# Second layer of a recurrent kernel: B ahead of the fills in three units, and the expert bias added by GpSimd

## The chip, the cores and the metric

The kernel runs on one core of a Trainium2 chip. The metric is the time of one execution on the device in microseconds (us). Each core has a TensorE (PE in the profile, with its weight loads as PEld), a VectorE (DVE), a ScalarE (ACT), a GpSimd (POOL) and a SyncE (SP), which here only issues DMAs. Each engine runs its own instructions strictly in the order of the program and waits for the others through semaphores.

## The reference

Two layers work on 8 sequences of 1024 tokens with 128 features. Each layer computes x + s * silu(f): s is a selective state-space recurrence and f a mixture of experts, both of the layer-normed x. In both layers the recurrence has 256 channels with 16 states each:

```
h = exp(d_t * A) * h + (d_t * x_t) * B_t
y_t = sum over the states of h * C_t
```

The second layer's mixture sends each token to one of 8 experts:

```
mask = (top_idx == e)
h = relu(x @ w1[e] + b1[e])
y = h @ w2[e] + b2[e]
out = out + mask * y
```

The change concerns b2[e] and the order of work around it.

## The kernel before

**Bodies and units.** The program is a row of bodies. Body n (0 to 15) runs the recurrence of one sequence of one layer: bodies 0 to 7 are the first layer, 8 to 15 the second. A body has 32 units: 2 halves of the channels (128 partitions each) times 16 states, each on a tile of 128x1024 (channels x time). Beside its own recurrence a body prepares the next sequence (the "front": norm, convolution, projections, step sizes), finishes the one before it (the "back": output projection, gating, residual), and in bodies 8 to 15 runs the expert blocks of its own sequence.

**One unit k** goes through the engines in this order:

- ACT makes the decay exp(d * A) three units ahead (`act_core`, L918).
- PE broadcasts row B of the state over the partitions into one of two PSUM tiles, for unit k+1, as soon as the scan of unit k-1 has freed that tile (`pe_b`, L884).
- DVE multiplies it by u = d * x in place ("u x B", `dve_inject`, L935), then does what the fronts and backs want of DVE in that unit (`dve_side` of unit k-1), then scans over time (`dve_scan`, L943).
- POOL multiplies the scan by row C, broadcast from DRAM by SP (`pool_core`, L950: the "product"). There are two scan tiles, so DVE may not scan unit k+2 before product k is done. DVE waits for this ahead of u x B, or, in the units listed in `POOL_BEHIND` (0, 1, 2, 4 to 7, 12 to 15, 23, 26, 28, 30), ahead of the scan.
- PE transposes and adds the products over the states, two units later (`pe_y`, L902).

**The fills.** All other work of PE (fronts, backs, expert blocks) writes into two PSUM banks, side_ps, in turn; each piece is a "fill", which ACT or DVE then takes out and frees. `FRONT` and `BACK` give the unit and the bank of each fill. In bodies 7 to 15 (plan 1) all front and back fills use bank 1 and all block fills bank 0. The front of the second layer has, among others, z1 at unit 14, z2 and z3 at 17 and 18, the step-size fills dt00, dt01, dt10, dt11 at 16, 19, 23 and 25, and the projections proj0 and proj1 at 20 and 22; the back has out0 at 13 and out1 at 15. In each unit PE does, in program order: the block fill, the other fills, B of the next unit, and the transposes of y. Two hand-written sets change that: in units in `AFTER_B` the fills of fronts and backs come after B, and in units in `BLOCKS_AFTER_B` the block fill does.

**The expert blocks.** The tokens of a sequence are sorted by expert, by scatter DMAs that POOL issues in units 9 to 12 of the body before (two a unit, L433); results are gathered by DMAs in units 1 to 4 of the body after. There are 15 blocks of 128 tokens. At unit 2i the fill YT{i} transposes block i and does the second product of block i-1; at unit 2i+1 the fill H{i} does the first product of block i. Names: H0 to H14, YT0 to YT15. The second product adds the bias b2 as one more matrix product, of a row of 128 ones with the bias row (L382); on PE each float32 product is two passes:

```
mm = pe.matmul(bank[:, 0:DM], ones_row[:, :], expert[n % 2][0:1, 2 * FF + FB:2 * FF + FB + DM],
               start=False, stop=True)
```

The expert's loaded tile holds b2 on all 128 partitions (`np.broadcast_to` in `kernel`). ACT takes YT{i} out: the transposed block (L402) and y of the block before (L404); ACT takes H{i} out with its relu (L409).

**SP's queue.** In each unit SP first issues the load of C three units ahead, which waits for the product of unit k-1 (L871). In even units `sp_blocks` (L357 on) waits until ACT has taken YT{i}, stores y of block i-1 (L362), and loads the rows of block i+1 (L353) and, after reading the expert's number into a register, that expert's weights (L355).

**ACT's order.** In each unit ACT does the block's part, the back's, the front's, and then, in units 12 and 19 (`act_silu`), all Silus at once, with a table load before and after, and last the decay of unit k+3.

**POOL's order.** In each unit: product, back (residual add of 128x1024 at unit 22, L1051), u for the second half (unit 1, L960), the softplus adds of the front (L966, L969), scatters or gathers. At units 22 and 26 ACT's exponential (L618) waits for a softplus add L966, and DVE's maximum (L825) for that exponential.

Of the kernel before, what the change touches and what calls it, by code (L numbers as in the profile page):

```python
# [21 lines left out]
ALU = mybir.AluOpType  # L22
# [36 lines left out]
def build(nc, T, out):  # L59
    ctx = ExitStack()  # L60
    with ctx:
# [24 lines left out]
        ones_row = sb("ones_row", [1, P])  # L86
# [101 lines left out]
        slots_ready, experts_ready = sem("slots_ready"), sem("experts_ready")  # L188
        zeroed, scattered, gathered = sem("zeroed"), sem("scattered"), sem("gathered")
# [45 lines left out]
        AFTER_B = [{13, 15, 17, 19, 21, 23, 25}, {3, 8, 14, 16}]  # L235
        BLOCKS_AFTER_B = {14, 20, 21}
# [111 lines left out]
        def sp_load_block(sp, B, s, par, i):  # L348
            j = i % 2

            if i == 0:
                sp.wait_ge(scattered, 16 * TILES * (s + 1))
            sp.dma_start(block_x[j][:, :], T[f"sorted_x{par}"][i * P:(i + 1) * P, :]).then_inc(block_in[j], 16)  # L353
            e = sp.value_load(block_expert[par][0:1, i:i + 1], min_val=0, max_val=E1 - 1)
# [3 lines left out]
        def sp_blocks(sp, B, s, par, k):  # L358
            i = k // 2
            if k % 2 == 0 and 1 <= i <= BLOCKS:  # L360
                taken(sp, B, f"YT{i}")
                sp.dma_start(T[f"sorted_y{par}"][(i - 1) * P:i * P, :], block_y[(i - 1) % 2][:, :])\  # L362
                    .then_inc(block_out[(i - 1) % 2], 16)
            if k % 2 == 0 and i + 1 < BLOCKS:
                sp_load_block(sp, B, s, par, i + 1)

        def pe_blocks(pe, B, s, k):
            i = k // 2
            if k % 2 == 0 and i <= BLOCKS:
# [7 lines left out]
                if i >= 1:  # L377
                    n = i - 1
                    for m in range(FB):
                        pe.matmul(bank[:, 0:DM], hidden[n % 2][:, m * P:(m + 1) * P],  # L380
                                  expert[n % 2][:, FF + m * DM:FF + (m + 1) * DM], start=(m == 0), stop=False)
                    mm = pe.matmul(bank[:, 0:DM], ones_row[:, :], expert[n % 2][0:1, 2 * FF + FB:2 * FF + FB + DM],  # L382
                                   start=False, stop=True)
# [10 lines left out]
        def act_blocks(act, B, s, k):  # L394
# [11 lines left out]
            if k % 2 == 1 and i < BLOCKS:  # L406
# [4 lines left out]
                a.then_inc(done, 1)  # L411

# [35 lines left out]
        def sp_front(sp, B, layer, s, g, q, k):  # L448
# [4 lines left out]
            if layer == 1 and k == UNITS - 1:  # L453
                sp_load_block(sp, B, s, q, 0)
# [670 lines left out]
        def _(pe):  # L1125
# [36 lines left out]
            def body(g, like):  # L1162
                for k in range(UNITS):
# [9 lines left out]
                    pe_b(pe, g, k, like % 2)  # L1173
                    if layer_at(like) == 1 and k in BLOCKS_AFTER_B:
                        pe_blocks(pe, (g, like), g - SEQS, k)
                    if late:
                        pe_side(pe, g, like, k)
# [58 lines left out]
        def _(dve):  # L1236
# [18 lines left out]
            def dve_prepare(dve, k):  # L1255

                if k == 4:
# [11 lines left out]
                    link(dve.memset(ones_row[:, :], 1.0))  # L1269
# [69 lines left out]
        def _(pool):  # L1339
            def body(g, like):  # L1340
                for k in range(UNITS):
                    front = g + 1 - SEQS if layer_at(like + 1) == 1 else None
                    back = g - 1 - SEQS if layer_at(like - 1) == 1 else None
                    pool_waits(pool, front, back, k)
                    if 0 <= like < 2 * SEQS:
# [17 lines left out]
PREP_GAIN = PREP_PLAIN + CH + 2 + 4 + CH + CH  # L1363
# [70 lines left out]
```

## Time and profile before

| | us |
|---|---|
| median of 3 runs | 2486.25 |
| lowest and highest run | 2480.49, 2496.74 |
| the profiled execution | 2480.78 |
| span of its instructions | 2478.9 |

The span runs from the first to the last instruction that the profiler recorded; 1.9 us of the execution lie around it. The profile gives busy time by engine, groups of equal instructions by line, who waited for whom, and each instruction in order of time. Body 10 lies at about 1533 to 1689 us, body 12 at about 1850 to 2008.

### The profile page before, as it was taken

What the parts mean: (1) busy time and instruction counts of PE and PEld (TensorE: products, weight loads), DVE (VectorE), ACT (ScalarE), POOL (GpSimd) and SP (SyncE); (2) the same over time, 40 slices, a digit from 0 to 9 for tenths busy, and PEclk for the clock granted to TensorE, in tenths of its full rate; (3) what the DMA queues carried; (4) which work ended last, traced back from release to release, by engine and by line L of the source; (5) the groups of instructions that cost most, each with busy time, mean ns of one, the idle gap of its engine ahead of it and who ended that gap; (6) DMA issues with size and microseconds to landing.
All of it is one profiled execution on the core that took longest, in us unless ns stands there. A gap on an engine that the chain in (4) does not pass through costs nothing.

```text
span 2478.9 us, 33920 instructions
## 1 busy us (share of the span) xinstructions
PE 1983.5 (80%) x10936; PEld 1438.4 (58%) x10936; DVE 2249.2 (91%) x2395; ACT 1388.4 (56%) x2258; POOL 1567.6 (63%) x740
## 2 busy tenths in 40 slices
PE   6787868878787878868698896978979879698685
PEld 3455646555554656555466665656756666576574
DVE  3599999999999999999989989999899898988996
ACT  3555555646555555636457475574755746657452
POOL 0356656666666666667666676766667676666755
PEclk9897989989797989889699897998879989789787
DMA  1333434434333434433466665665556656556573
GB/s 42 110 133 118 149 121 142 138 114 146 128 137 119 145 121 143 138 126 134 152 201 196 195 202 188 195 202 190 194 174 198 210 177 199 179 191 209 180 239 119
DMA packets 189110, 396.16 MB, mean 160 GB/s; under 512 B 20800, under 2 KB 105088, under 8 KB 188928
## 3 DMA queue, kind: packets, MB, share of 16 engines
q1 hardware_dynamic: 182880, 384.63, 47.8%
q0 software_dynamic: 4096, 8.40, 1.1%
q8 instruction: 94, 1.54, 0.3%
q10 hardware_dynamic: 1952, 0.87, 0.1%
q14 instruction: 88, 0.72, 0.1%
HBM read 370.36 MB, written 23.46 MB: 159 GB/s over the span
## 4 chain that ended last, share of the span: by engine, by line
issue 30%; POOL 26%; PE 21%; DVE 17%; DMA 2%; ACT 2%; POOLq 1%; DVEq 0%; SPq 0%; ACTq 0%
POOL weighted L950 19%; DVE hs L943 6%; DVE b_ps L935 5%; PE y_ps L902 4%; PE side_ps L493 4%; PE b_ps L884 2%; POOL g_tok L438 2%; DMA block_x<-sorted_x 2%; POOL sp_t L966 2%; PE side_ps L380 1%; POOL sorted_x L433 1%; PE side_ps L390 1%; PE side_ps L546 1%; PE side_ps L500 1%; PE side_ps L525 1%
## 5 line engine op out<-in xcount | busy, mean ns | idle before, releaser
L950 POOL TENSOR_TENSOR weighted<-hs,c_sb 128x1024 f32<-128x1024 f32 x512 | 1222.0, 2389 | 780.9 <-DVE hs L943 771.2
L943 DVE TENSOR_TENSOR_SCAN hs<-decay,b_ps 128x1024 f32<-128x1024 f32 x512 | 1168.4, 2282 | 33.6 <-POOL weighted L950 13.7
L935 DVE TENSOR_TENSOR b_ps<-u,b_ps 128x1024 f32<-128x1024 f32 x512 | 619.7, 1210 | 102.2 <-PE b_ps L884 94.4
L918 ACT ACTIVATE decay<-dt,A 128x1024 f32<-128x1024 f32 x512 | 585.3, 1146 | 76.8 <-DVE hs L943 76.3
L902 PE MATMUL y_ps<-ident,weighted 128*128 128x128 f32 x4096 | 620.4, 302 | 7.2 <-POOL weighted L950 7.2
L902 PEld LDWEIGHTS y_ps<-ident,weighted 128*128 128x128 f32 x4096 | 553.7, 158 | 99.4 <-issue 33.9
L884 PE MATMUL b_ps<-parts,spread 96*128 96x512 bf16 x1024 | 344.5, 421 | 225.0 <-DVE hs L943 224.9
L884 PEld LDWEIGHTS b_ps<-parts,spread 96*128 96x128 bf16 x1024 | 88.6, 104 | 372.9 <-DVE hs L943 263.0
L493 PE MATMUL side_ps<-xnT,conv_mm 128*128 128x512 f32 x512 | 243.4, 620 | 1.6 <-ACT xl L588 0.8
L588 ACT ACTIVATE xl<-side_ps,conv_b 128x512 f32<-128x512 f32 x64 | 44.0, 688 | 211.7 <-PE side_ps L493 211.7
L493 PEld LDWEIGHTS side_ps<-xnT,conv_mm 128*128 128x128 f32 x512 | 96.9, 199 | 105.9 <-issue 100.6
L390 PE MATMUL side_ps<-block_xT,expert 128*128 128x128 f32 x960 | 141.2, 295 | 12.9 <-ACT block_y L404 12.9
L402 ACT ACTIVATE block_xT<-side_ps 128x128 f32<-128x128 f32 x120 | 33.0, 275 | 194.2 <-PE side_ps L382 136.1
L390 PEld LDWEIGHTS side_ps<-block_xT,expert 128*128 128x128 f32 x960 | 131.1, 212 | 17.0 <-ACT block_y L404 9.3
L376 PE MATMUL side_ps<-ident,block_x 128*128 128x128 f32 x120 | 38.0, 317 | 74.2 <-DMA block_x<-sorted_x 47.6
L409 ACT ACTIVATE values<-side_ps,expert 128x128 f32<-128x128 f32 x224 | 63.6, 366 | 54.0 <-PE side_ps L390 53.7
L409 ACT ACTIVATE keys<-side_ps,expert 128x128 f32<-128x128 f32 x256 | 72.2, 363 | 30.2 <-PE side_ps L390 29.3
L533 PE MATMUL side_ps<-proj_rows,dt_w 64*128 64x512 f32 x64 | 42.6, 750 | 55.0 <-DVE expert L689 55.0
L966 POOL TENSOR_TENSOR sp_t<-sp_t,x_tok 128x1024 f32<-128x1024 f32 x16 | 38.1, 2378 | 76.0 <-ACT sp_t L625 76.0
L380 PE MATMUL side_ps<-expert,keys 128*128 128x128 f32 x512 | 82.2, 314 | 3.0 <-ACT keys L409 3.0
L546 PE MATMUL side_ps<-keys,xnT 128*128 128x512 f32 x128 | 79.1, 703 | 5.4 <-ACT dt L613 3.1
L561 PEld LDWEIGHTS side_ps<-values,expert 128*128 128x128 f32 x512 | 73.2, 206 | 15.0 <-issue 4.2
(168 smaller groups left out, 2745.4 us busy)
## 6 DMA issues: line engine op xcount, KB each, us to landing
c_sb<-c_rows SPq DMA_DIRECT2D x512, 512.0 KB, 3.8
expert<-in_experts SPq DMA_DIRECT2D x120, 578.0 KB, 4.7
block_x<-sorted_x SPq DMA_DIRECT2D x120, 64.0 KB, 3.5
sorted_y<-block_y SPq DMA_DIRECT2D x120, 64.0 KB, 3.6
x_tok<-in_x SPq DMA_DIRECT2D x8, 512.0 KB, 4.5
x_back<-in_x SPq DMA_DIRECT2D x8, 512.0 KB, 5.8
x<-x_back SPq DMA_DIRECT2D x8, 512.0 KB, 3.4
x_tok<-x SPq DMA_DIRECT2D x8, 512.0 KB, 5.6
```

Source lines behind the costliest of these rows:

```text
L380: pe.matmul(bank[:, 0:DM], hidden[n % 2][:, m * P:(m + 1) * P], expert[n % 2][:, FF + m * DM:FF + (m + 1) * DM], start=(m == 0), stop=False)
L390: mm = pe.matmul(bank[:, m * P:(m + 1) * P], expert[i % 2][:, m * P:(m + 1) * P], block_xT[i % 2][:, :], start=True, stop=True)
L409: a = act.activation(hidden[i % 2][:, m * P:(m + 1) * P], bank[:, m * P:(m + 1) * P], ACT.Relu, bias=expert[i % 2][:, 2 * FF + m:2 * FF + ...
L493: mm = pe.matmul(bank[:, :], conv_mm[layer][:, c, tap, :], xnT[:, col:col + HALF], start=(tap == 0), stop=(tap == TAPS - 1))
L546: pe.matmul(bank[:, :], xnT[:, TAPS + j * P:TAPS + (j + 1) * P], keys[:, :], start=True, stop=True).then_inc(done, 1)
L884: mm = pe.matmul(b_ps[kb % 2][:, cols], spread[:, n, :], parts[side][:, cols], start=True, stop=True)
L902: mm = pe.matmul(y_ps[:, cols], weighted[kr % 4][:, cols], ident[:, :], is_transpose=True, start=(layer == 1 and n == 0 and j % 4 == 0), s ...
L918: act.activation(decay[ka % 4][:, :], dt[p if own else 1 - p][:, c, :], ACT.Exp, scale=A[layer][:, c, n:n + 1]).then_inc(decay_ready, 1)
L935: dve.tensor_tensor(b_ps[k % 2][:, :], u[:, c, :], b_ps[k % 2][:, :], ALU.mult).then_inc(inject_ready, 1)
L943: dve.tensor_tensor_scan(hs[k % 2][:, :], decay[k % 4][:, :], b_ps[k % 2][:, :], 0.0, ALU.mult, ALU.add)\
L950: pool.tensor_tensor(weighted[k % 4][:, :], hs[k % 2][:, :], c_sb[k % 4][:, :], ALU.mult)\
L966: pool.tensor_tensor(sp_t, sp_t, sp_a[c], ALU.add).then_inc(shifted, 1)
```

## The change

Three things are done.

1. In plan 1 the front and back fills of units 15 and 22 come after B, and the block fill of unit 15 too (unit 14's were after B already).
2. In units where both come after B, the front and back fills now come ahead of the block fill (unit 14: z1, then YT7; unit 15: out1, then H7).
3. The product of the row of ones with the bias goes from PE. POOL adds the bias to y in SBUF, 128x128, at the head of unit 2i, ahead of that unit's product, once ACT has taken YT{i}. SP's store of y waits for that add. SP's loads are split: the rows of block i+1 come ahead of the store, the expert's weights behind it.

The rest follows from these: the tile of ones and its memset are gone.

```diff
-        AFTER_B = [{13, 15, 17, 19, 21, 23, 25}, {3, 8, 14, 16}]
-        BLOCKS_AFTER_B = {14, 20, 21}
+        AFTER_B = [{13, 15, 17, 19, 21, 23, 25}, {3, 8, 14, 15, 16, 22}]
+        BLOCKS_AFTER_B = {14, 15, 20, 21}
...
-        def sp_load_block(sp, B, s, par, i):
+        def sp_load_rows(sp, B, s, par, i):
             j = i % 2
-
             if i == 0:
                 sp.wait_ge(scattered, 16 * TILES * (s + 1))
             sp.dma_start(block_x[j][:, :], T[f"sorted_x{par}"][i * P:(i + 1) * P, :]).then_inc(block_in[j], 16)
+
+        def sp_load_expert(sp, B, s, par, i):
+            j = i % 2
             e = sp.value_load(block_expert[par][0:1, i:i + 1], min_val=0, max_val=E1 - 1)
             sp.dma_start(expert[j][:, :], T["experts"][bass.ds(e, 1)].rearrange("a p n -> p (a n)"))\
                 .then_inc(expert_in[j], 16)
 
         def sp_blocks(sp, B, s, par, k):
             i = k // 2
+            if k % 2 == 0 and 1 <= i and i + 1 < BLOCKS:
+                taken(sp, B, f"YT{i}")
+                sp_load_rows(sp, B, s, par, i + 1)
+            if k == 0:
+                sp_load_rows(sp, B, s, par, 1)
             if k % 2 == 0 and 1 <= i <= BLOCKS:
-                taken(sp, B, f"YT{i}")
+                sp.wait_ge(bias_added, BLOCKS * s + i)
                 sp.dma_start(T[f"sorted_y{par}"][(i - 1) * P:i * P, :], block_y[(i - 1) % 2][:, :])\
                     .then_inc(block_out[(i - 1) % 2], 16)
             if k % 2 == 0 and i + 1 < BLOCKS:
-                sp_load_block(sp, B, s, par, i + 1)
+                sp_load_expert(sp, B, s, par, i + 1)
...
                     for m in range(FB):
-                        pe.matmul(bank[:, 0:DM], hidden[n % 2][:, m * P:(m + 1) * P],
-                                  expert[n % 2][:, FF + m * DM:FF + (m + 1) * DM], start=(m == 0), stop=False)
-                    mm = pe.matmul(bank[:, 0:DM], ones_row[:, :], expert[n % 2][0:1, 2 * FF + FB:2 * FF + FB + DM],
-                                   start=False, stop=True)
+                        mm = pe.matmul(bank[:, 0:DM], hidden[n % 2][:, m * P:(m + 1) * P],
+                                  expert[n % 2][:, FF + m * DM:FF + (m + 1) * DM], start=(m == 0), stop=(m == FB - 1))
                 mm.then_inc(done, 1)
...
+        def pool_blocks(pool, B, s, k):
+            i = k // 2
+            if k % 2 == 0 and 1 <= i <= BLOCKS:
+                n = (i - 1) % 2
+                taken(pool, B, f"YT{i}")
+                pool.tensor_tensor(block_y[n][:, :], block_y[n][:, :], expert[n][:, 2 * FF + FB:2 * FF + FB + DM], ALU.add)\
+                    .then_inc(bias_added, 1)
...
                     pe_b(pe, g, k, like % 2)
+                    if late:
+                        pe_side(pe, g, like, k)
                     if layer_at(like) == 1 and k in BLOCKS_AFTER_B:
                         pe_blocks(pe, (g, like), g - SEQS, k)
-                    if late:
-                        pe_side(pe, g, like, k)
...
                     pool_waits(pool, front, back, k)
+                    if layer_at(like) == 1:
+                        pool_blocks(pool, (g, like), g - SEQS, k)
                     if 0 <= like < 2 * SEQS:
                         pool_core(pool, g, k)
```

## Rows read from the trace of the kernel before

**Rows 1.** Busy us (share of the span) and instructions of each engine.

```profile
PE 1983.5 (80%) x10936; PEld 1438.4 (58%) x10936; DVE 2249.2 (91%) x2395; ACT 1388.4 (56%) x2258; POOL 1567.6 (63%) x740
```

**Rows 2.** Waits of DVE in bodies 8 to 15: total us, times, longest.

```profile
DVE b_ps L935 <- PE b_ps L884: 75.8, 62, 5.9
DVE hs L943 <- POOL weighted L950: 10.6, 11, 1.4
```

**Rows 3.** Groups by line: busy us, mean ns | idle before, releaser.

```profile
L950 POOL TENSOR_TENSOR weighted<-hs,c_sb 128x1024 f32<-128x1024 f32 x512 | 1222.0, 2389 | 780.9 <-DVE hs L943 771.2 <-issue 6.4 <-PE y_ps L902 1.2
...
L433 POOL DMA_INDIRECT sorted_x<-xn,slot_of x64 | 63.2, 988 | 15.0 <-issue 14.7 <-PE y_ps L902 0.3
...
L382 PE MATMUL side_ps<-expert,ones_row 1*128 1x128 f32 x240 | 62.7, 343 | 0.0
...
L825 DVE SCALAR_TENSOR_TENSOR sum_tok<-sum_tok,xn 128x1024 f32<-128x1024 f32 x16 | 39.3, 2455 | 3.0 <-ACT xn L618 3.0
...
L1421 POOL MEMSET const-float32-1.0<- 128x1 f32 x1 | 0.1, 104 | 0.0
```

**Rows 4.** Timeline of body 12, units 13 to 18: start, us, instruction [idle before, releaser].

```profile
1916.93 0.18 PEld L376 LDWEIGHTS side_ps<-ident,block_x 128*128 128x128 f32 x1 [2.41 <-DMA block_x<-sorted_x]
...
1918.57 7.11 POOL L950 TENSOR_TENSOR weighted<-hs,c_sb 128x1024 f32<-128x1024 f32 x3
...
1920.96 2.29 DVE L943 TENSOR_TENSOR_SCAN hs<-decay,b_ps 128x1024 f32<-128x1024 f32 x1 [1.40 <-POOL weighted L950]
...
1926.95 1.23 DVE L935 TENSOR_TENSOR b_ps<-u,b_ps 128x1024 f32<-128x1024 f32 x1 [3.70 <-PE b_ps L884]
...
1934.76 1.21 DVE L935 TENSOR_TENSOR b_ps<-u,b_ps 128x1024 f32<-128x1024 f32 x1
```

**Rows 5.** Timeline of body 10, units 15 to 18.

```profile
1604.62 2.29 DVE L943 TENSOR_TENSOR_SCAN hs<-decay,b_ps 128x1024 f32<-128x1024 f32 x1 [1.43 <-POOL weighted L950]
...
1607.37 1.23 DVE L935 TENSOR_TENSOR b_ps<-u,b_ps 128x1024 f32<-128x1024 f32 x1 [0.46 <-PE b_ps L884]
...
1608.86 0.33 PE L376 MATMUL side_ps<-ident,block_x 128*128 128x128 f32 x1 [0.75 <-DMA block_x<-sorted_x]
...
1615.95 1.23 DVE L935 TENSOR_TENSOR b_ps<-u,b_ps 128x1024 f32<-128x1024 f32 x1 [0.69 <-PE b_ps L884]
```

**Rows 6.** Stretches of bodies 12 and 10: length, busy us (count), granted clock, DMA.

```profile
1915.00:1928.00 13.00, 11.05 (x63) 9.96 (x63) 7.81 (x9) 7.01 (x15) 10.10 (x6) 0.74 0.73 241
...
1603.00:1611.00 8.00, 7.25 (x58) 6.34 (x57) 6.12 (x8) 4.26 (x9) 6.26 (x3) 1.00 0.72 227
```

**Rows 7.** Timeline of body 12, units 19 to 24.

```profile
1941.74 0.69 ACT L612 ACTIVATE x_tok<-side_ps,dt_bs 128x512 f32<-128x512 f32 x1 [0.58 <-PE side_ps L538]
...
1946.40 2.36 POOL L950 TENSOR_TENSOR weighted<-hs,c_sb 128x1024 f32<-128x1024 f32 x1 [1.24 <-DVE hs L943]
...
1949.76 1.23 DVE L935 TENSOR_TENSOR b_ps<-u,b_ps 128x1024 f32<-128x1024 f32 x1
1949.79 0.27 ACT L404 ACTIVATE block_y<-side_ps 128x128 f32<-128x128 f32 x1
...
1957.92 1.23 DVE L935 TENSOR_TENSOR b_ps<-u,b_ps 128x1024 f32<-128x1024 f32 x1 [2.58 <-PE b_ps L884]
...
1962.49 1.05 ACT L618 ACTIVATE x_tok<-sp_t 128x1024 f32<-128x1024 f32 x1
...
1965.74 1.21 DVE L825 SCALAR_TENSOR_TENSOR sp_e<-sp_e,x_tok 128x1024 f32<-128x1024 f32 x1
```

**Rows 8.** Timeline of body 12, units 6 and 7.

```profile
1878.28 0.33 PE L376 MATMUL side_ps<-ident,block_x 128*128 128x128 f32 x1 [0.42 <-DMA block_x<-sorted_x]
...
1884.09 1.23 DVE L935 TENSOR_TENSOR b_ps<-u,b_ps 128x1024 f32<-128x1024 f32 x1 [1.65 <-PE b_ps L884]
```

More of the change, by code:

```diff
@@ L85, in build @@
         diag_d = sb("diag_d", [P, CH, P])
-        ones_row = sb("ones_row", [1, P])
         out_w = [sb(f"out_w{l}", [P, CH, DM]) for l in range(2)]
@@ L188, in build @@
         slots_ready, experts_ready = sem("slots_ready"), sem("experts_ready")
+        bias_added = sem("bias_added")
         zeroed, scattered, gathered = sem("zeroed"), sem("scattered"), sem("gathered")
@@ L453, in sp_front @@
             if layer == 1 and k == UNITS - 1:
-                sp_load_block(sp, B, s, q, 0)
+                sp_load_rows(sp, B, s, q, 0)
+                sp_load_expert(sp, B, s, q, 0)
         def at(layer, k, names):
@@ L1268, in dve_prepare @@
                         link(dve.tensor_scalar(diag_d[:, c, :], ident[:, :], skip_d[:, c:c + 1], None, ALU.mult))
-                    link(dve.memset(ones_row[:, :], 1.0))
                     link(dve.memset(ones_e[:, :], 1.0))
@@ L1362 @@
 PREP_PLAIN = PREP_CONV + 2 + 1 + CH + 1 + CH
-PREP_GAIN = PREP_PLAIN + CH + 2 + 4 + CH + CH
+PREP_GAIN = PREP_PLAIN + CH + 1 + 4 + CH + CH
 PREP_ALL = PREP_GAIN + CH + 1 + CH
```

## The prediction, made before the change was run

> **What bounds the kernel now.** I read the busy table first: VectorE (DVE) is busy 91% of the span and GpSimd (POOL) 63% [rows 1], so a change on PE can pay only through the 9% in which DVE stands still. Then the list of waits, cut to bodies 8 to 15, the second layer: the products of u and B stand 75.8 us for the broadcast B of PE, the scans 10.6 us for the products of POOL [rows 2]. Then the timeline, body by body. The waits for B sit in few places. Product 16 stands 3.70 us for B in body 12 [rows 4] and 3.7 to 4.3 us in bodies 9, 11, 13 and 14, but only 0.46 us in body 10 [rows 5] and 0.7 in body 8. Product 23 stands 2.58 us [rows 7] and 2.2 to 5.9 us in all seven bodies 8 to 14. Product 7 stands 1.65 us [rows 8], 1.0 to 2.4 in the seven. What the POOL chain costs shows at unit 15: the scan stands 1.40 us for the product of unit 13 [rows 4], 1.1 to 1.4 in the seven. There POOL is busy without a gap from unit 9 on, because eight scatter instructions of 0.99 us [rows 3] lie between its products.
>
> **The price of the bias add.** The row of ones costs PE 62.7 us in 240 passes, two to a block [rows 3]: 0.52 us for each of 120 blocks, 0.48 at full clock. In its place POOL gets 120 adds of 128x128, which it has nowhere in this trace. The nearest POOL row is the product of 128x1024, 2389 ns [rows 3]: pro rata 0.30 us. The bounds are 0.1 us (a POOL memset of one column, 104 ns) and 0.99 us (the scatter instruction) [rows 3]; a gain below nothing is excluded, since POOL gives up no work. I take pro rata plus that 0.1 as fixed cost: d = 0.4 us.
> The Trainium skill (GPSIMD Engine Reference, "Performance versus the Vector engine") has a two-input add of 2048 elements at 4497 ns, which with the 2389 ns here for 1024 leaves, as an estimate, 0.28 us of fixed cost and 0.55 us for 128 elements. By that price the sum below would end some 2 us higher. No run here shows it yet.
>
> **Step A, unit 7.** B of 7 comes behind the block transpose with second product (YT3) and a convolution fill. YT3 loses 0.48 us on PE. It also waited 0.42 us for its rows [rows 8]; SP now asks for these rows before the store of y, one issue (0.37 us) earlier. PE arrives up to 0.9 us earlier; I count 0.5, as PE can meet the next wait. DVE goes on without a gap from there to scan 9, so this stays: 7 x -0.5 = -3.5 us.
>
> **Step B, units 10 to 15.** POOL has no gap here, and nothing hides the adds: those at units 10 and 12 lie ahead of product 13, for which scan 15 waits, so scan 15 comes 2d = 0.8 us later; the add at unit 14 puts d on product 14, for which u x B of unit 16 waits. ACT has written y in time for these three. 7 x +0.8 = +5.6 us. SP waits in unit 14 for product 13 before c and the next rows, so its queue moves with POOL, less the 0.37 us that the rows gain on the store. The expert's load stays behind the bias, as that add reads the buffer it fills; it is asked for some 1.3 us after the rows as before and is needed only three units on.
>
> **Step C, units 14 to 18.** Let S be the start of scan 15 (1920.96 in body 12, 1604.62 in body 10). u x B of unit 18 starts at S+13.8 in body 12 [rows 4] and S+11.3 in body 10 [rows 5]. The difference is PE's clock: the mean granted is 0.74 of full in the one stretch, so half of it at the lower level, 1.2 GHz, and 1.00 in the other [rows 6]. In both PE stood 2.41 us [rows 4] for the rows of block 7 in unit 14; afterwards the clock fell in five bodies of seven. In the new order B of 16 goes out ahead of out1 and H7, as soon as scan 14 has ended, and z1 goes ahead of YT7, into the stall (it can start once out0 has been taken by DVE, about 0.9 us before the rows land), so PE idles less there. At full clock I then get: u x B of 16 at S+2.4+d (product 14), out1's 1.1 us on DVE behind it, scan 16 ends S+7.1+d, and with 3.45 us a unit u x B of 18 starts S+10.9. B of 17 stands behind YT8, whose rows landed at S+4.2 in body 10 [rows 5] and now some 0.4 earlier: B of 17 is there by S+6, in time. B of 18 was S+11.0 in body 10, 0.9 earlier now (rows and one bias). So the unit-15 fills moved behind B cost nothing by unit 18. Gain: 13.8 to 14.3 less 10.9, some 3.1 us, in five bodies (-15.5), 0.5 in bodies 8 and 10 (-1.0).
>
> **Step D, units 20 to 24.** Here a wait is added that has no cover. POOL's add of block 9 stands at the head of unit 20, ahead of product 20, and waits until ACT has written y. ACT does that only at 1949.79 to 1950.06 [rows 7]: in unit 19 it does the last step-size fill (1941.74) and then all Silus with two table loads. Product 20 started at 1946.40 [rows 7]. So POOL is held 3.7 us (3.0 to 3.8 in the seven bodies), less what PE gains on the chain YT8, YT9, step-size fill: two biases and the earlier rows, 1.4, against 0.5 that DVE gains there in body 10; I take 2.9. Behind the add on POOL wait product 20, product 21 and then what unit 22 does; on SP the store of y and the expert's load wait, and c of unit 24, asked for behind product 20, still lands ten us before its use. DVE's u x B of 22 (1949.76) waits for product 20, whose slack was 1.0 us. It stands 2.9 + 0.4 + 0.1 - 1.0 = 2.4 us in each of seven bodies.
> How much of this is left at scan 24? The wait for B at product 23, 2.58 us, is gone: B of 23 now comes before the projection fill, and DVE arrives 2.4 us later. But PE is busy without a gap from unit 22 to B of 24, so putting B of 23 ahead brings B of 24 only the 0.5 us of a bias; on its own the edit at unit 22 would have moved the gap on by one unit. The next late thing is POOL: products 20, 21, 22, the residual add and the softplus add (2.36 us each) now end 2.4 us later against u x B of 20, ACT's exponential (1962.49) follows, and DVE's maximum (L825, 1965.74) waits for it: 0.5 us late. That maximum took 1.21 us because POOL was idle [rows 7]; with POOL at work beside it such a step takes 2455 ns on the mean [rows 3], so 0 to 1.3 us more. I take +1.0 for bodies 9, 10, 12, 13, 14 (+5.0), +2.7 for body 8, whose u x B of 24 was early, and -1.5 for body 11, whose wait at 23 was 5.9: together +6.2. Bounds per body: 0 (the stall fits into the old gap) and 3.1 us (all of 3.7 + 0.4 - 1.0 stays).
>
> **The rest.** In body 15 ACT is 1.6 us late at unit 20, +1.2 us there, against biases gone from PE at units 9 and 27: +0.5. Body 7 also gets the new order (its unit 22 and 15 fills), but its waits sit elsewhere: 0. In units 2 to 8 and 24 to 30 an add of 0.4 us fits in POOL's gaps or its slack of 2 us and more.
>
> **Sum.** -3.5 + 5.6 - 16.5 + 6.2 + 0.5 = -7.7 us, said as -7. On the profiled execution (2480.78 us, span 2478.9 and 1.9 around it) this is 2474; the median of the runs lies 5.5 us above that execution and would give 2479. I say 2477 us.
>
> **Rivals.**
> 1. *The wait of POOL at unit 20 decides (slower).* If ACT's write comes no earlier and PE is not ready when DVE resumes, all of 3.1 us stays at scan 24, 7 x 3.1 = 21.7, and step C pays half (-8) as the clock drops in some bodies: -3.5 + 5.6 - 8 + 21.7 + 0.5 = +16, 2496 us or so. For it: the write ends 3.7 us after product 20's old start. Against it: the 2.58 us gap at product 23 directly behind, which takes up such a delay. It decides from where the stall passes that gap. Chance 0.2.
> 2. *The clock falls at unit 14 all the same.* YT7 still waits, and PE waits twice more, for products 12 and 13, which come later by step B. Then step C pays nothing: -7.7 + 16.5 = +9, 2489 us. For it: five of seven bodies fell. Against it: z1 fills half the stall. Chance 0.15.
> 3. *Both gaps close (faster).* If POOL's stall is wholly absorbed and B of 24 keeps up because PE holds its full clock in units 20 to 23, products 16 and 23 lose their waits: step D becomes 7 x -2.3 = -16 in place of +6, sum -30, 2450 us. Against it: even with PE as early as DVE's scans allow, ACT's write comes 4.6 us (B, y, H and fill on PE) and 8.3 us (ACT, from 1941.74 to 1950.06) after scan 17, against 11.5 us to product 20, so with the add some 1 us of stall is left. Chance 0.15.
> The forecast has 0.5. The change does do what it says: the moved fills and the biases have rows of their own.
>
> **Range and chances.** The range 2458 to 2498 takes in rivals 1 and 2, the price d from 0.3 to 0.99 (per body 2 x 0.6 us in step B, and step C's gain pays part) and half of rival 3. A measurement of this kernel can tell about 1% from no change, 25 us. Faster by more, under 2461: most of rival 3, 0.14. Slower by more, over 2511: only rival 1 with a dear add, 0.07. The rest, 0.79, is within 1%.
>
> **What would show it.** Right: the wait at product 16 gone and scan 15 some 0.8 us later behind scan 9; POOL's add at unit 20 ending about when ACT's write does, and u x B of 22 standing 2 to 3 us for product 20, a wait that the trace of before does not have; the wait at product 23 gone or moved to 24; adds of 0.3 to 0.6 us. Wrong: no DVE wait for POOL at product 22, the clock at half in unit 15 in most bodies, or adds near 1 us.

## The result and the profile after

The changed kernel is slower: 2496.3 us median (2491.45 to 2499.5, 20 runs) against 2484.55 (2473.17 to 2496.74, 20 runs) of the kernel before, ratio 1.0046 with interval 1.0034 to 1.0059. The forecast was 2477 us, 7 us less; it came out some 12 us more. The profiled execution spans 2496.9 us, 18.0 more than before: that of before lay 4 us below its median, that of after 3 us above, so the differences by place below add up to some 6 us more than the medians differ.

The busy table of the kernel after:

```profile
PE 1922.6 (77%) x10696; PEld 1400.6 (56%) x10696; DVE 2240.0 (90%) x2394; ACT 1388.2 (56%) x2258; POOL 1636.4 (66%) x860
```

Against [rows 1], PE has lost the 240 passes and 61 us, and POOL has 120 instructions and 69 us more. DVE works 9 us less, in a span that is 18 longer: it waits more. The list of its waits in bodies 8 to 15 (total us, times, longest) says for whom:

```profile
DVE b_ps L949 <- PE b_ps L898: 48.3, 33, 4.0
DVE b_ps L949 <- POOL weighted L964: 23.9, 16, 2.9
DVE sp_e L839 <- ACT x_tok L632: 23.8, 7, 3.4
DVE hs L957 <- POOL weighted L964: 21.2, 20, 1.4
```

L949 is the u x B, L957 the scan, L839 the maximum that was L825, L842 below the clip at the end of a body that was L828. Against [rows 2] the wait for B fell from 75.8 to 48.3 us, as the change was to bring about: -27.5. But two waits are there that the trace of before hardly had in these bodies (0.2 us in all), of u x B for POOL's product (23.9) and of the maximum for ACT (23.8), and the scans wait 10.6 us more. Together that is +30.8 us. The groups by line (busy us, mean ns | idle before, releaser) hold what goes off:

```profile
L423 POOL TENSOR_TENSOR block_y<-block_y,expert 128x128 f32<-128x128 f32 x120 | 64.1, 535 | 68.6 <-ACT block_y L409 67.9
...
L980 POOL TENSOR_TENSOR sp_t<-sp_t,x_tok 128x1024 f32<-128x1024 f32 x16 | 44.9, 2804 | 74.9 <-ACT sp_t L639 74.9
...
L842 DVE TENSOR_SCALAR dt<-dt 128x1024 f32<-128x1024 f32 x16 | 31.2, 1950 | 1.5 <-POOL dt L983 1.1
```

The new line L423 is the add: 535 ns, and POOL stands 67.9 us ahead of it until ACT has written y. The clip took 44.5 us before, 13.3 more than now. 30.8 - 13.3 = 17.5 us of the 18.0. The rest cancels: DVE's other steps are 4.1 us longer, its other idle time is 3.6 us shorter.

Where does it lie? I took the time from the end of one scan to the end of the next, unit by unit, after minus before, and added it over bodies 8 to 15:

| units | forecast | measured, us |
|---|---|---|
| 31, 0, 1 (from one body to the next) | 0 | -13.3 + 0.2 + 20.5 = +7.4 |
| 2 to 6 | 0 | +4.5 |
| 7 (step A) | -3.5 | -3.9 |
| 8 to 12 | | +0.9 |
| 13 to 15 (step B) | +5.6 | +5.4 |
| 16 to 18 (step C) | -16.5 | -17.0 + 0.3 + 5.2 = -11.5 |
| 22 to 24 (step D) | +6.2 | +18.3 - 22.8 + 20.1 = +15.6 |
| others | +0.5 | -1.0 |

Steps A and B are as forecast. Three places are not: step D, the border between bodies, and the end of step C. The table compares one execution of each kernel. Of the runs below, those that leave these places alone repeat the first two (border: +6.6 in run 2, +7.2 in run 4; step D: +15.8 in run 6, and in run 2 with PE's old order). The end of step C does not repeat: unit 18 has +5.2 here, +0.5 in run 4 and +6.6 in run 6, with the same program in these units.

**Units 20 to 24.** Timeline of body 12 (start, us, instruction [idle before, releaser]), three rows of before that [rows 7] leave out, and then after the change:

```profile
1942.64 1.21 DVE L935 TENSOR_TENSOR b_ps<-u,b_ps 128x1024 f32<-128x1024 f32 x1
...
1960.06 2.35 POOL L966 TENSOR_TENSOR sp_t<-sp_t,x_tok 128x1024 f32<-128x1024 f32 x1
...
1966.88 2.27 DVE L943 TENSOR_TENSOR_SCAN hs<-decay,b_ps 128x1024 f32<-128x1024 f32 x1
```

```profile
1953.98 1.21 DVE L949 TENSOR_TENSOR b_ps<-u,b_ps 128x1024 f32<-128x1024 f32 x1
...
1960.69 0.27 ACT L409 ACTIVATE block_y<-side_ps 128x128 f32<-128x128 f32 x1
...
1961.03 0.46 POOL L423 TENSOR_TENSOR block_y<-block_y,expert 128x128 f32<-128x128 f32 x1 [4.54 <-ACT block_y L409]
...
1961.45 4.68 POOL L964 TENSOR_TENSOR weighted<-hs,c_sb 128x1024 f32<-128x1024 f32 x2
...
1963.89 1.23 DVE L949 TENSOR_TENSOR b_ps<-u,b_ps 128x1024 f32<-128x1024 f32 x1 [2.95 <-POOL weighted L964]
...
1967.13 2.27 DVE L957 TENSOR_TENSOR_SCAN hs<-decay,b_ps 128x1024 f32<-128x1024 f32 x1
...
1968.35 0.46 POOL L423 TENSOR_TENSOR block_y<-block_y,expert 128x128 f32<-128x128 f32 x1 [2.23 <-ACT block_y L409]
...
1969.49 2.35 POOL L964 TENSOR_TENSOR weighted<-hs,c_sb 128x1024 f32<-128x1024 f32 x1 [0.68 <-PE y_ps L916]
...
1973.96 1.28 DVE L829 TENSOR_TENSOR u<-proj_rows,parts 32x1024 f32<-32x1024 f32 x1
...
1974.12 3.33 POOL L980 TENSOR_TENSOR sp_t<-sp_t,x_tok 128x1024 f32<-128x1024 f32 x1
...
1977.48 1.06 ACT L632 ACTIVATE x_tok<-sp_t 128x1024 f32<-128x1024 f32 x1 [4.15 <-POOL sp_t L980]
...
1978.65 2.20 DVE L839 SCALAR_TENSOR_TENSOR sp_e<-sp_e,x_tok 128x1024 f32<-128x1024 f32 x1 [3.41 <-ACT x_tok L632]
1979.98 1.18 POOL L423 TENSOR_TENSOR block_y<-block_y,expert 128x128 f32<-128x128 f32 x1 [0.22 <-ACT block_y L409]
1980.77 2.27 DVE L957 TENSOR_TENSOR_SCAN hs<-decay,b_ps 128x1024 f32<-128x1024 f32 x1
```

POOL idles 4.54 us for ACT's y (1960.69), products 20 and 21 follow (L964, x2), and u x B of 22 stands 2.95 us for product 20. From u x B of 20 to u x B of 22 it is 9.91 us, 7.12 before (1942.64 to 1949.76). The wait at product 23 (2.58 us in [rows 7]) is gone, but in its place the maximum waits 3.41. From u x B of 22 to scan 24 it is 16.88 us, 17.12 before (1949.76 to 1966.88): 0.24 of the 2.79 is given back.

The rows also tell the two holds apart. The add of unit 22 (1968.35) waits for ACT too, but it has ended before scan 22 has (1969.40), and product 22, which needs that scan, starts at 1969.49. In bodies 9 to 14 product 22 starts 0.1 us after the end of scan 22, as before the change; only in body 8 does the add hold it, by 1.2 us. So in six of the seven bodies it is the hold at unit 20 that DVE and the rest of POOL's chain pay for.

**Body 11 to 12.** The same stretch of the kernel before, and then of the one after:

```profile
1842.14 2.36 POOL L969 TENSOR_TENSOR dt<-dt,sum_tok 128x1024 f32<-128x1024 f32 x1
...
1844.46 2.34 POOL L950 TENSOR_TENSOR weighted<-hs,c_sb 128x1024 f32<-128x1024 f32 x1
1844.53 2.82 DVE L828 TENSOR_SCALAR dt<-dt 128x1024 f32<-128x1024 f32 x1 [0.16 <-POOL dt L969]
...
1847.27 0.36 SPq L353 DMA_DIRECT2D block_x<-sorted_x  x1
...
1851.55 0.47 PE L376 MATMUL side_ps<-ident,block_x 128*128 128x128 f32 x1 [5.49 <-DMA block_x<-sorted_x]
...
1853.85 1.23 DVE L935 TENSOR_TENSOR b_ps<-u,b_ps 128x1024 f32<-128x1024 f32 x1 [0.79 <-PE b_ps L884]
```

```profile
1851.74 2.36 POOL L983 TENSOR_TENSOR dt<-dt,sum_tok 128x1024 f32<-128x1024 f32 x1
...
1854.04 0.47 POOL L423 TENSOR_TENSOR block_y<-block_y,expert 128x128 f32<-128x128 f32 x1
1854.13 0.93 DVE L842 TENSOR_SCALAR dt<-dt 128x1024 f32<-128x1024 f32 x1 [0.16 <-POOL dt L983]
1854.45 5.22 POOL L964 TENSOR_TENSOR weighted<-hs,c_sb 128x1024 f32<-128x1024 f32 x2
...
1857.72 0.36 SPq L352 DMA_DIRECT2D block_x<-sorted_x  x1
...
1862.26 0.47 PE L383 MATMUL side_ps<-ident,block_x 128*128 128x128 f32 x1 [6.61 <-DMA block_x<-sorted_x]
...
1864.54 1.23 DVE L949 TENSOR_TENSOR b_ps<-u,b_ps 128x1024 f32<-128x1024 f32 x1 [3.77 <-PE b_ps L898]
```

Before, product 30 starts 0.07 us ahead of DVE's clip, and the clip takes 2.82 us. After, the add holds product 30 back: the clip starts 0.09 us behind the short add and 0.32 us ahead of the product, and takes 0.93. This is the -13.3. It does not last: SP asks for the rows of block 0 behind product 30, 5.98 us after the softplus add began instead of 5.13 (the product starts 0.39 us later against that add, and beside the clip it takes 2.8 us instead of 2.34), and B of unit 1 stands on PE behind the transpose of these rows. So u x B of 1 comes 12.80 us after that add began, 11.71 before.

**Units 14 to 18.** Timeline of body 12 after the change, and of the stretch of its unit 16 the length, the busy us of PE, PEld, DVE, ACT and POOL, the granted clock and the DMA share:

```profile
1933.84 2.29 DVE L957 TENSOR_TENSOR_SCAN hs<-decay,b_ps 128x1024 f32<-128x1024 f32 x1 [1.42 <-POOL weighted L964]
...
1936.61 1.23 DVE L949 TENSOR_TENSOR b_ps<-u,b_ps 128x1024 f32<-128x1024 f32 x1 [0.48 <-POOL weighted L964]
...
1937.81 0.33 PE L383 MATMUL side_ps<-ident,block_x 128*128 128x128 f32 x1 [2.31 <-DMA block_x<-sorted_x]
...
1946.07 1.23 DVE L949 TENSOR_TENSOR b_ps<-u,b_ps 128x1024 f32<-128x1024 f32 x1 [1.56 <-PE b_ps L898]
```

```profile
1936.00:1941.00 5.00, 3.19 (x13) 2.25 (x14) 4.51 (x8) 1.29 (x3) 3.28 (x3) 0.75 0.95 324
```

With S the start of scan 15, u x B of 16 starts at S+2.77 (forecast S+2.4+d), and the 3.70 us of [rows 4] are gone. u x B of 18 comes at S+12.23, not S+10.9: PE stands 2.31 us for the rows of block 8 in unit 16, its clock falls there (0.75 on the mean, so half of the stretch at 1.2 GHz), and product 18 waits 1.56 us for its B. Bodies 9, 10, 12 and 13 have this. PE stands there for those rows in bodies 8, 11 and 14 too (2.3, 0.9 and 2.0 us), but keeps its full clock.

### The profile page after: what moved, and what is told of

It reads as the page before. It is cut to its first block, busy times and chain, and to the rows that moved or that the text cites. A ratio compares the mean times of both kernels' runs of the same rounds, so it can differ in the third digit from the quotient of the medians.

```text
span 2496.9 us, 33671 instructions
## 1 busy us (share of the span) xinstructions
PE 1922.6 (77%) x10696; PEld 1400.6 (56%) x10696; DVE 2240.0 (90%) x2394; ACT 1388.2 (56%) x2258; POOL 1636.4 (66%) x860
## 4 chain that ended last, share of the span: by engine, by line
issue 31%; POOL 25%; DVE 22%; PE 16%; DMA 2%; ACT 2%; POOLq 1%; DVEq 0%; SPq 0%; ACTq 0%
POOL weighted L964 17%; DVE hs L957 8%; DVE b_ps L949 7%; PE y_ps L916 3%; PE side_ps L507 3%; POOL sorted_x L446 2%; POOL sp_t L980 2%; PE b_ps L898 2%; DMA block_x<-sorted_x 1%; POOL g_tok L451 1%; PE side_ps L395 1%; PE side_ps L560 1%; DVE stats L712 1%; PE side_ps L539 1%; DVE parts L834 1%
## 5 line engine op out<-in xcount | busy, mean ns | idle before, releaser
L964 POOL TENSOR_TENSOR weighted<-hs,c_sb 128x1024 f32<-128x1024 f32 x512 | 1224.9, 2395 | 661.8 <-DVE hs L957 651.9
L957 DVE TENSOR_TENSOR_SCAN hs<-decay,b_ps 128x1024 f32<-128x1024 f32 x512 | 1168.6, 2282 | 44.6 <-POOL weighted L964 24.3
L949 DVE TENSOR_TENSOR b_ps<-u,b_ps 128x1024 f32<-128x1024 f32 x512 | 619.2, 1209 | 94.6 <-PE b_ps L898 64.0
L395 PE MATMUL side_ps<-block_xT,expert 128*128 128x128 f32 x960 | 142.3, 296 | 51.1 <-ACT block_y L409 48.1
L395 PEld LDWEIGHTS side_ps<-block_xT,expert 128*128 128x128 f32 x960 | 130.2, 211 | 57.6 <-ACT block_y L409 30.5
L423 POOL TENSOR_TENSOR block_y<-block_y,expert 128x128 f32<-128x128 f32 x120 | 64.1, 535 | 68.6 <-ACT block_y L409 67.9
L980 POOL TENSOR_TENSOR sp_t<-sp_t,x_tok 128x1024 f32<-128x1024 f32 x16 | 44.9, 2804 | 74.9 <-ACT sp_t L639 74.9
L1071 ACT ACTIVATE dt<-side_ps 128x512 f32<-128x512 f32 x64 | 37.0, 598 | 86.1 <-PE side_ps L1000 85.6
```

What stands on the lines that cost most here:

```text
L395: mm = pe.matmul(bank[:, m * P:(m + 1) * P], expert[i % 2][:, m * P:(m + 1) * P], block_xT[i % 2][:, :], start=True, stop=True)
L423: pool.tensor_tensor(block_y[n][:, :], block_y[n][:, :], expert[n][:, 2 * FF + FB:2 * FF + FB + DM], ALU.add)\
L949: dve.tensor_tensor(b_ps[k % 2][:, :], u[:, c, :], b_ps[k % 2][:, :], ALU.mult).then_inc(inject_ready, 1)
L957: dve.tensor_tensor_scan(hs[k % 2][:, :], decay[k % 4][:, :], b_ps[k % 2][:, :], 0.0, ALU.mult, ALU.add)\
L964: pool.tensor_tensor(weighted[k % 4][:, :], hs[k % 2][:, :], c_sb[k % 4][:, :], ALU.mult)\
L980: pool.tensor_tensor(sp_t, sp_t, sp_a[c], ALU.add).then_inc(shifted, 1)
```

## The experiments

The theory that I took to the chip: the hold of POOL at unit 20 is what costs (step D), and the order of PE on its own is worth its step C. The rival: the order is worth nothing beside the adds. The value by place is again read as in the table.

**1 and 2: one part alone.** The first run puts only PE's new order on the kernel before (the sets, and the two `if` swapped); the second takes it back from the kernel after, so that only the adds and SP's order stay.

```diff
-        AFTER_B = [{13, 15, 17, 19, 21, 23, 25}, {3, 8, 14, 16}]
-        BLOCKS_AFTER_B = {14, 20, 21}
+        AFTER_B = [{13, 15, 17, 19, 21, 23, 25}, {3, 8, 14, 15, 16, 22}]
+        BLOCKS_AFTER_B = {14, 15, 20, 21}
```

> The kernel before with the new order of PE's fills alone; the bias stays a product on PE. Theory (the order pays at units 16 to 18, the adds on POOL cost): the wait of u x B of 16 for B goes in five bodies, units 16 to 18 get some 12 us shorter over the eight bodies, the wait at 23 only moves to 24; no waits for POOL at 22; about 2473 us, 12 below before. Rival (the new order is worth nothing by itself, what it gains at 16 is lost by unit 24): 2484, as before.

Measured: 2474.03 us (2467.87 to 2480.5) against 2483.58, ratio 0.9953 (0.9936 to 0.9971). As expected in time. Units 16 to 18 give -20.1 + 1.6 + 9.6, but units 23 and 24 only -15.9 + 13.2: the gap at 23 moves on by one unit.

> The kernel before with the adds on POOL and SP's new order alone; PE's order of before. Theory: the stalls at units 13 to 15 (+5), 22 to 24 (+16) and at the border of the bodies (+7) are all there without the gain at 16 to 18: 2508 to 2512 us. Rival (the new order of PE causes the loss): 2484 to 2490. Rival (order and adds hardly touch each other's places, but the order is worth nothing): 2496, as after.

Measured: 2494.53 us (2491.39 to 2498.05), 1.0037 (1.0023 to 1.005). The theory falls, the rival stands: with the old order the kernel after is as slow as with the new one. Unit 16 gives -17.0 here too, so that wait goes without PE's new order as well, with two bias passes fewer on PE and the rows asked for first (which by themselves bring nothing: run 5). In this run and in run 1 the granted clock from scan 14 to u x B of 16 is 1.00 on the mean in all of bodies 8 to 14; before it was 0.67 to 0.69 in the five with the long wait. Units 22 to 24 have +18.5 - 22.4 + 19.7 with the old order as with the new, so what stands there is not PE's order.

**3 and 4: the adds behind the product.** First all of them, then those of units 20 and 22 alone:

```diff
-                    if layer_at(like) == 1:
+                    if layer_at(like) == 1 and k not in (20, 22):
                         pool_blocks(pool, (g, like), g - SEQS, k)
                     if 0 <= like < 2 * SEQS:
                         pool_core(pool, g, k)
+                    if layer_at(like) == 1 and k in (20, 22):
+                        pool_blocks(pool, (g, like), g - SEQS, k)
```

> The kernel after with each add of POOL behind the product of its unit instead of ahead of it; everything else as after. Theory (the place of the add costs, not the add): product 20 no longer waits for ACT, product 30 and with it the rows of the next body's block 0 come in time; the chain of units 10 to 13 keeps its two adds: 2496 - 14 - 7 = 2475 us, u x B of 22 not waiting for POOL. Rival (the 120 adds cost by their 0.5 us and by contention with DVE wherever they stand): 2493 to 2496.

Measured: 2492.0 us (2484.15 to 2497.13), 1.0031 (1.0014 to 1.0047): the rival. Units 22 to 24 fell to +6.1 - 22.0 + 22.0, but unit 31 lost its gain (0.0, the clip is long again) while unit 1 kept +12.7, and units 12 to 15 move by +4.0 - 1.3 + 7.4 - 3.8: u x B of 12 and 14 wait 0.7 to 1.7 us for B there. My reading, not tried by itself, is that an add behind the product holds SP's store, and the loads behind it, for the length of a product.

> The kernel after with only the adds of units 20 and 22 behind the product of their unit. Theory: the 2.9 us wait of u x B of 22 for POOL goes in seven bodies, units 22 to 24 come back to within 2 us in sum of before: 2496 - 14 = 2482 us; unit 1 still waits for B as in after. Rival (what unit 22 loses, the wait for B at 23 and 24 gives back, so the place is worth nothing): 2493 to 2496.

Measured: 2485.81 us (2478.27 to 2493.48), 1.0004 (0.9986 to 1.0023), 10.5 us less than the kernel after. Units 22 to 24 have +3.3 - 22.3 + 22.0 = +3.0 in place of +15.6. So the hold of POOL ahead of products 20 and 22 (by the rows above, of 20) is what step D costs. Groups by line and timeline of body 12 of this run:

```profile
L423 POOL TENSOR_TENSOR block_y<-block_y,expert 128x128 f32<-128x128 f32 x120 | 65.0, 542 | 22.5 <-ACT block_y L409 21.7
L980 POOL TENSOR_TENSOR sp_t<-sp_t,x_tok 128x1024 f32<-128x1024 f32 x16 | 38.1, 2380 | 76.7 <-ACT sp_t L639 76.7
```

```profile
1958.61 1.23 DVE L949 TENSOR_TENSOR b_ps<-u,b_ps 128x1024 f32<-128x1024 f32 x1 [1.94 <-PE b_ps L898]
...
1960.60 3.33 POOL L964 TENSOR_TENSOR weighted<-hs,c_sb 128x1024 f32<-128x1024 f32 x1
...
1961.84 3.18 DVE L839 SCALAR_TENSOR_TENSOR sp_e<-sp_e,x_tok 128x1024 f32<-128x1024 f32 x1
```

POOL's idle time ahead of the adds is 21.7 us instead of 67.9, and the softplus add is short again. But u x B of 24 now waits for its B, and the maximum lies beside product 23 and takes 3.18 us, where it took 1.21 beside an idle POOL [rows 7]. The gap at 23 is not free cover: DVE comes earlier to steps that then lie beside POOL's, and both take longer.

**5 and 6: the rows earlier.** On the kernel before, the rows of the next block ahead of the store; on the kernel after, the rows of block 0 in unit 30 instead of 31.

```diff
+            if k % 2 == 0 and 1 <= i and i + 1 < BLOCKS:
+                taken(sp, B, f"YT{i}")
+                sp_load_rows(sp, B, s, par, i + 1)
```

```diff
-            if layer == 1 and k == UNITS - 1:
+            if layer == 1 and k == UNITS - 2:
                 sp_load_rows(sp, B, s, q, 0)
+            if layer == 1 and k == UNITS - 1:
                 sp_load_expert(sp, B, s, q, 0)
```

> The kernel before with one thing of SP's new order: the rows of the next block are asked for ahead of the store of y, the weights behind it; the bias stays on PE, PE's order is that of before. Theory (the wait of PE for the rows in unit 14, and the lower clock behind it, are cured by the earlier rows as well as by the new order of PE, so the two gains overlap): PE's wait in unit 14 goes from 1.9 to 1.5 us, the clock stays at its full level in unit 15 in most of the bodies 9 and 11 to 14, u x B of 16 waits under 1 us; 2472 to 2478 us. Rival (the two bias passes gone from each YT are what cures unit 16 when the adds go to POOL): 2484, as before, with the waits of 3.7 us at 16.

Measured: 2483.55 us (2478.07 to 2491.8) against 2482.95, 1.0005 (0.9983 to 1.0027): no gain. PE's wait for the transpose in unit 14 of body 12, in the kernel before and then in this run:

```profile
1916.96 0.45 PE L376 MATMUL side_ps<-ident,block_x 128*128 128x128 f32 x1 [1.95 <-ACT keys L409]
```

```profile
1923.10 0.42 PE L383 MATMUL side_ps<-ident,block_x 128*128 128x128 f32 x1 [1.95 <-ACT keys L416]
```

With the rows asked for one issue earlier the wait is still there, and the clock is 0.74 on the mean in the stretch 1921 to 1934, as in [rows 6]. PE's rows name ACT, which takes H6 out: the program waits for that ahead of YT7, whose second product needs it. In the kernel before the rows had landed 0.95 us ahead of this transpose, in this run 1.48; ACT had ended 0.24 us ahead of it in both. I had put that stall down to the rows because the row of the weight load names the DMA.

> The kernel after with one move on SP: the rows of block 0 of the next body are asked for in unit 30, ahead of the wait for the bias add, instead of in unit 31 behind it. Theory (unit 1 waits for B behind YT0, and YT0 for these rows, which come late because product 30 and the store wait for the add): the wait of u x B of unit 1, 2.3 to 4 us in seven bodies, goes: 2496 - 20 = 2476 us. Rival (B of unit 1 is late because PE itself is, at the lower clock): 2493 to 2496, the wait at unit 1 over 2 us still.

Measured: 2485.58 us (2481.76 to 2491.62), 1.0016 (1.0001 to 1.0031). The time lies between the theory (2476) and the rival (2493 to 2496). Unit 1 went from +20.5 to -3.7, but unit 2 to +25.3, so the border gains nothing (units 31 to 2: +8.6, in the kernel after +8.9); units 3 to 7 have -9.8 in place of -0.9, for which no cause was sought. Timeline at that place:

```profile
1861.05 2.05 PE L395 MATMUL side_ps<-block_xT,expert 128*128 128x128 f32 x8 [5.35 <-DMA expert<-in_experts]
...
1864.85 1.23 DVE L950 TENSOR_TENSOR b_ps<-u,b_ps 128x1024 f32<-128x1024 f32 x1 [3.72 <-PE b_ps L899]
```

Now H0 (L395) waits for the weights of block 0, still asked for behind product 30, and B of unit 2 behind it. Both loads have to move.

**7, 8 and 10: what the bias on PE can reach.** The bias stays on PE, with the new order, the rows ahead of the store, and block 0's rows in unit 30 (7); then unit 23's fills behind B as well (8); then 7 with the weights of block 0 in unit 30 too (10).

```diff
-        AFTER_B = [{13, 15, 17, 19, 21, 23, 25}, {3, 8, 14, 15, 16, 22}]
+        AFTER_B = [{13, 15, 17, 19, 21, 23, 25}, {3, 8, 14, 15, 16, 22, 23}]
```

> A version that may beat both: the bias as a product on PE as before, the new order of PE's fills, the rows ahead of the store, and the rows of block 0 asked for in unit 30. Theory: 2474 of the new order alone, less the 3 us or so that u x B of unit 1 waits before, and less some of the 9.6 us that unit 18 waits more in that run: 2466 to 2472 us. Rival (everything is already in the new order): 2474.

Measured: 2466.22 us (2461.93 to 2468.98), 0.9931 (0.991 to 0.9953), as expected.

> As the run before it, and the fills of unit 23 (the step-size fill dt10) behind B too. Theory (putting B ahead at unit 22 alone only moved the wait from 23 to 24, because B of 24 stands behind dt10): the wait of u x B of 24 for B, some 2 us in seven bodies, goes: 8 to 13 us below that run, 2455 to 2462. Rival (DVE's maximum L839/L825 in unit 24 waits for POOL and ACT in any case): the same time as the run before it.

Measured: 2466.04 us (2460.06 to 2469.97), 0.993 (0.9908 to 0.9953), the rival: units 23 and 24 stay at -15.8 + 12.1. The wait of u x B of 24 for B did go, from 2.3 us in run 7 to 0.6 in each of bodies 8 to 14. But in its place DVE's maximum (L834 here) waits 0.3 to 1.6 us for ACT, and beside product 23 it takes 1.7 to 3.0 us, where run 7 has 1.21. Body 12 of this run:

```profile
1950.86 2.55 DVE L834 SCALAR_TENSOR_TENSOR sp_e<-sp_e,x_tok 128x1024 f32<-128x1024 f32 x1 [0.78 <-ACT x_tok L627]
```

So a second limit lies right behind the gap, without any add on POOL: the chain of softplus add, exponential and maximum.

> The bias on PE, PE's new order, rows ahead of the store, and both loads of block 0 in unit 30. Theory: the 4 us that unit 2 still lost in the run with the rows alone go: 2460 to 2464 us. Rival (that was the clock): 2466, as that run.

Measured: 2465.13 us (2462.32 to 2470.84) against 2486.96, 0.9908 (0.988 to 0.9935). The intervals of 7 and 10 overlap: the weights bring nothing in time that these runs show, though unit 2 goes from +4.3 to -0.3.

**9 and 12: the kernel after, mended.** Number 9 is run 4 with both loads of block 0 in unit 30; 12 is 9 with PE's old order.

```diff
-            if layer == 1 and k == UNITS - 1:
+            if layer == 1 and k == UNITS - 2:
                 sp_load_rows(sp, B, s, q, 0)
+            if layer == 1 and k == UNITS - 1 and layer_at(B[1]) != 1:
                 sp_load_expert(sp, B, s, q, 0)
...
                         sp_blocks(sp, (g, like), g - SEQS, like % 2, k)
+                        if k == UNITS - 2 and like + 1 < 2 * SEQS:
+                            sp_load_expert(sp, (g, like), g + 1 - SEQS, (like + 1) % 2, 0)
```

> The kernel after with its two costly places mended together: the adds of units 20 and 22 behind the product, and both loads of the next body's block 0 in unit 30 (its rows ahead of the wait for the bias add, its weights behind the store of y). Theory (the loss sits in these two places; with the rows alone in unit 30 the wait only moved from unit 1 to unit 2, for H0 waits for the weights): units 0 to 3, +24 in after, come down to under +8, units 22 to 24 to +3: 2496 - 10 - 16 = 2470 us. Rival (POOL's 120 adds still delay DVE elsewhere): 2480 or more.

Measured: 2461.14 us (2458.96 to 2463.96), 0.9894 (0.9867 to 0.992): 9 us better than expected. Units 31, 0 and 1 are -13.3 + 0.5 - 3.7, units 22 to 24 +2.7 - 22.3 + 22.4. The clip keeps its 0.93 us and u x B of unit 1 waits for nothing; part of it comes back at unit 3 (+6.9, a wait for B of up to 2.7 us):

```profile
1831.36 0.35 SPq L352 DMA_DIRECT2D block_x<-sorted_x  x1
...
1833.23 0.93 DVE L843 TENSOR_SCALAR dt<-dt 128x1024 f32<-128x1024 f32 x1
...
1836.28 1.20 DVE L950 TENSOR_TENSOR b_ps<-u,b_ps 128x1024 f32<-128x1024 f32 x1
```

> The mended version of after (adds of units 20 and 22 behind the product, block 0 loaded in unit 30) with PE's order of before, so that units 14, 15 and 22 have their fills ahead of B again. Theory (with the bias gone from PE the wait at product 16 goes without any new order, as in the run with the adds alone, so the order is worth nothing beside the adds): 2460 to 2464 us, no wait over 1 us for B at 16, at 23 up to 2.6 us and so many less at 24. Rival (the order pays here the 10 us that it pays alone): 2470 us, with waits for B at 16.

Measured: 2456.78 us (2451.33 to 2461.35) against 2480.14 in the same series, 0.9898 (0.9873 to 0.9923): the same ratio as run 9. PE's new order brings nothing beside the adds, for the second time. Units 23 and 24 are -10.2 + 10.4. These two beat both kernels, by about 1% the one before.

**11: who starts first.** On run 10, POOL writes a spare tile of 128x256 ahead of product 30 (a delay and nothing else), to hold the product back as the add does.

```diff
+                    if k == 30 and layer_at(like + 1) == 1:
+                        pool.memset(spacer30[:, :], 0.0)
```

> As the run before it, with an instruction on POOL that the result does not need, a memset of 128x256, ahead of product 30 in the bodies 7 to 14. It tests why DVE's clip (TENSOR_SCALAR L842, 128x1024) took 2.8 us in unit 31 before and 0.93 us in after: both it and product 30 are released by the same softplus add of POOL. Theory (whichever of the two starts first holds the way to SBUF that both need; in after the bias add of 0.46 us let DVE go first): the clip takes about 0.9 us, product 30 some 2.8 instead of 2.35, unit 31 is 1.9 us shorter in seven bodies: 10 to 13 us below the run before it, 2450 us or so. Rival (the clip is short for another reason, such as the time at which it falls): 2.8 us still, and the same time.

Measured: 2461.19 us (2456.95 to 2470.19), 0.9892 (0.9863 to 0.9922). Timeline of the same place:

```profile
1830.52 0.31 POOL L1358 MEMSET spacer<- 128x256 f32 x1
1830.62 0.76 DVE L838 TENSOR_SCALAR dt<-dt 128x1024 f32<-128x1024 f32 x1
1830.79 5.21 POOL L960 TENSOR_TENSOR weighted<-hs,c_sb 128x1024 f32<-128x1024 f32 x2
```

The clip takes 0.76 or 0.77 us in all eight bodies with the memset (2.82 in run 10), and unit 31 has -14.5: shown. Of that at most 4 us stay against run 10 (the intervals overlap), because unit 3 then waits for B (+19.0, up to 5.8 us in one body; run 10 has +2.3 there). Why, no run looks into.

## Why the prediction was wrong

Nearly every sign that the prediction asked for came: adds of 535 ns (within 0.3 to 0.6), the wait at product 16 gone, u x B of 22 standing 2 to 3 us for product 20, the wait at 23 gone. Its sum still had the wrong sign; the time lies inside the stated range, 2458 to 2498, on the other side of no change.

- **Step A** (-3.5): -3.9. **Step B** (+5.6): +5.4, but the delay shows at scans 13 and 14 (+2.6, +2.2) and scan 15's wait is as before (1.42 us).
- **The price d** (0.4): 0.535 on the mean, 0.46 where the add lies alone and 1.18 beside a DVE step. The estimate that the prediction gave from the Trainium skill (GPSIMD Engine Reference, "Performance versus the Vector engine"), 0.55 us, was the better one.
- **Step D** (+6.2): +15.6. The failed term is "How much of this is left at scan 24?". The first half held: u x B of 22 stood 2.4 us later by the forecast, 18.3 / 7 = 2.6 by the trace. But the prediction let the gap at 23 take 1.4 of it back; it took 0.4 (22.8 - 20.1, over 7). Scan 24 comes 2.4 to 2.6 us later in the five bodies for which it had +1.0, 3.1 in body 8 (2.7) and -0.1 in body 11 (-1.5). In body 12 it is 2.55: the softplus add starts 2.72 us later against u x B of 20, which uses up the maximum's 2.2 us of slack in [rows 7] and leaves 0.5, as foreseen. Unforeseen was that the softplus add took 3.33 us instead of 2.35, beside DVE's L829, and the maximum 2.20 instead of 1.21: 1.97 us more. I had bounded the second at 1.3 and had not counted the first. That the hold costs this is shown by run 4; that the lengthening is what ate the gap is read from the rows (softplus adds 2804 ns on the mean with the hold, 2380 without), not tried by itself. Run 8, which closes the gap at 24 with no add on POOL, runs into the same maximum, late and long. Rival 1 named this mechanism, and its 2496 us are what was measured, though by another sum.
- **The rest** (adds in units 24 to 30 fit in POOL's gaps): the add of unit 30 did not. The border of bodies, +7.4, has no term in the forecast. What failed is that an add was priced by POOL's slack alone, and not by SP's queue behind product 30, which holds the loads of block 0. Runs 6 and 9 show it: with the rows asked for earlier the wait went from unit 1 to unit 2, with the weights too it left both (-13.3 + 0.5 - 3.7 in place of +7.4), with +6.9 at unit 3. Units 2 to 6, also put at 0, have +4.5; no run looks into these.
- **Step C** (-16.5): -11.5. The wait at 16 went as forecast, and with it the lower clock; the clock fell at unit 16 in four bodies, where PE now waits for the next block's rows, and 1.5 to 1.7 us came back at product 18 (rival 2, two units later than it had it). How often it falls there changes from execution to execution: in run 4, with the same program in these units, it fell in one body and step C gives -16.4, as forecast; in run 6 it fell in five. And the gain was put down to the order: runs 2 and 12 show that the adds with SP's order do it without (-17.0 and -16.3), run 1 that the order alone does it (-20.1). Two cures for one wait don't add.
- The stall of YT7 was not the rows (run 5), as the sum in step C had it, but ACT taking H6 out.

What stays open: why the clock falls at unit 16 in some bodies and not in others with a like wait, what holds B of unit 3 once the border is mended, and how unit 24 would go if the wait for B there and the late maximum were both removed.

## What to carry to other kernels

An operation moved to an engine with idle time costs what waits behind it: the queue of that engine from its wait on, and every queue that waits for one of the instructions held (here SP's loads for the next body). Price it at each place where it stands, the borders of the loop too; here an add of half a microsecond cost what was forecast at units 10 to 14, and decided the result at 20 and 30. And before a gap is counted as cover, look at what the engine will do earlier if the gap closes, and beside whom.

## What the hardware showed

- **The one that starts second pays.** DVE's clip of 128x1024 took 2.82 us when POOL's product had started 0.07 us ahead of it, 0.93 us behind the bias add, and 0.76 us behind the memset of run 11; the product that then started 0.2 to 0.3 us behind the clip took about 2.8 instead of 2.35. In all three cases the clip takes what was left of the POOL instruction ahead of it, and 0.55 us more: 2.34 - 0.07 = 2.27 of the product, 0.47 - 0.09 = 0.38 of the add, 0.31 - 0.10 = 0.21 of the memset. So the add helped because DVE came behind a short POOL instruction and ahead of a long one. DVE's scan and u x B, which read one input from PSUM, do not lengthen: 2.27 to 2.29 and 1.20 to 1.23 us throughout bodies 8 to 15 of the kernel after. The Trainium skill (GPSIMD Engine Reference, "Specifications") says that POOL's SBUF interfaces are shared with VectorE, with contention for DVE instructions in a two-port mode or with two SBUF inputs. The trace agrees: the clip, and the maximum with its two inputs from SBUF (1.21 us beside an idle POOL, 2.20 and 3.18 beside a product), are longer beside POOL's work.
- **A short POOL add has 0.46 us** for 128x128, against 2.39 for eight times as much, so a fixed part of some 0.18 us (0.46 less a seventh of the difference), and 1.18 beside the maximum in body 12.
- **One stall has two names.** In unit 14 of body 12 the weight load's row named the DMA and the matmul's row ACT; the transfer was moved and the wait stayed at 1.95 us, so ACT it was.
